# W1's load and its turning moved behind the first chunk's gathers and between its first-layer products

**Trace summary.** How to read it: one execution, slowest core, us unless ns; L and a number is a source line. 1 busy time by engine, 2 the same in 40 slices (tenths; PEclk the granted TensorE clock), 3 DMA queues, 4 the chain that set the end, 5 groups by cost and what they waited for, 6 DMA issues and landing times.

```text
span 774.4 us, 12159 instructions
## 1 busy us (share of the span) xinstructions
PE 709.6 (92%) x3432; PEld 509.5 (66%) x3432; DVE 647.9 (84%) x1665; ACT 432.5 (56%) x1403; POOL 226.6 (29%) x247
## 2 busy tenths in 40 slices
PE   2778998989899999999989999899989999998977
PEld 0355666756677876666766777666767787666756
DVE  2568999999998779989998669999999759999970
ACT  2243666665664546665655446656666436666741
POOL 6761434034603216031710504303641000110100
PEclk9998999999999999999999999999999999999989
DMA  6420000000000000000000000000000000000000
GB/s 207 138 80 2 5 2 4 0 3 3 4 1 3 3 0 6 1 3 2 7 2 1 8 1 4 3 1 4 5 3 1 1 1 2 0 2 1 0 1 0
DMA packets 7819, 9.96 MB, mean 13 GB/s; under 512 B 3915, under 2 KB 6715, under 8 KB 7366
## 3 DMA queue, kind: packets, MB, share of 16 engines
q1 hardware_dynamic: 2630, 7.86, 2.9%
q0 software_dynamic: 5120, 1.29, 1.9%
HBM read 9.13 MB, written 0.00 MB: 12 GB/s over the span
## 4 chain that ended last, share of the span: by engine, by line
PE 59%; DVE 24%; issue 10%; POOL 5%; ACT 1%; DVEq 1%; DMA 1%; SPq 0%; ACTq 0%; POOLq 0%
DVE sums L564 11%; PE x_ps L673 11%; PE v_ps L648 7%; PE v_ps L649 6%; PE v_ps L650 6%; PE a_ps L648 5%; PE a_ps L649 5%; PE a_ps L650 5%; PE s_ps L699 5%; PE s_ps L780 4%; POOL e_first L299 3%; POOL e_sb L317 2%; DVE sums L510 2%; PE pair_ps L757 2%; DVE scaled L502 2%
## 5 line engine op out<-in xcount | busy, mean ns | idle before, releaser
L441 ACT ACTIVATE scaled<-a_ps,x0c 128x128 f32<-128x128 f32 x1216 | 349.6, 369 | 288.7 <-PE a_ps L650 287.8
L564 DVE SCALAR_TENSOR_TENSOR sums<-v_ps,x0c,sums 128x128 f32<-128x128 f32 x1024 | 287.2, 343 | 64.2 <-PE v_ps L650 63.5
L648 PE MATMUL v_ps<-w_hi,x_hi 128*128 128x512 f32 x320 | 188.8, 590 | 15.7 <-DVE sums L564 15.5
L317 POOL DMA_INDIRECT e_sb<-in_tables,ids_now x140 | 151.8, 1084 | 40.6 <-issue 38.6
L333 POOL TENSOR_TENSOR diag_sb<-x0c,eye_sb 128x320 f32<-128x320 f32 x64 | 51.3, 804 | 374.4 <-PE s_ps L780 374.0
L673 PE MATMUL x_ps<-z_sb,w_sb 117*128 117x512 f32 (+1 forms) x210 | 111.5, 612 | 20.9 <-DVE e_parts L462 10.5
L650 PE MATMUL v_ps<-w_hi,x_lo 128*128 128x512 f32 x320 | 127.5, 398 | 0.0
L649 PE MATMUL v_ps<-w_lo,x_hi 128*128 128x512 f32 x320 | 127.4, 398 | 0.0
L648 PE MATMUL a_ps<-w_hi,x_hi 128*128 128x512 f32 (+1 forms) x320 | 124.0, 387 | 0.0
L649 PE MATMUL a_ps<-w_lo,x_hi 128*128 128x512 f32 (+1 forms) x320 | 123.5, 386 | 0.0
L650 PE MATMUL a_ps<-w_hi,x_lo 128*128 128x512 f32 (+1 forms) x320 | 123.2, 385 | 0.0
(11 more groups left out here) (78 smaller groups left out, 631.6 us busy)
## 6 DMA issues: line engine op xcount, KB each, us to landing
w_sb<-in_w SPq DMA_DIRECT2D x1, 2496.0 KB
e_sb<-in_tables,ids_now POOLq DMA_INDIRECT x140
s_sb<-in_w SPq DMA_DIRECT2D x2, 1024.0 KB, 7.8
wt_sb<-in_wt SPq DMA_DIRECT2D x1, 768.0 KB
s_sb<-in_w SPq DMA_DIRECT2D x1, 512.0 KB
wt_sb<-in_wt SPq DMA_DIRECT2D x1, 512.0 KB
w_raw<-in_w0a SPq DMA_DIRECT2D x1, 409.5 KB
w_raw<-in_w0b SPq DMA_DIRECT2D x1, 409.5 KB
```

Of the source, the lines that this page charges most:

```text
L317: pool.indirect_dma_start(out=e_sb[0:rows, i, :], out_offset=None, in_=tables, in_offset=bass.IndirectOffsetOnAxis(ap=ids_now[0:rows, 0, i ...
L441: last = nc.scalar.activation(scaled[:, s % 2, i, j, :], a_ps[n % 2][:, j * MAPS:(j + 1) * MAPS], ACT.Copy, scale=x0c[:, k % 4, s, lo + j: ...
L564: nc.vector.scalar_tensor_tensor(out=sums[:, s % 2, j, :], in0=v_ps[n % 2][:, j * MAPS:(j + 1) * MAPS], scalar=x0c[:, k % 4, s, lo + j:lo ...
L648: nc.tensor.matmul(to, high, w_high, start=True, stop=False)
```

**Timings so far.**

| | before |
|---|---|
| time, median of 3 runs | 776.8 us (775.51 to 777.07) |
| the profiled execution | 776.26 us, its span 774.4 us |
| mean granted TensorE clock | 0.987 |
| PE busy | 709.6 us (92%) |
| VectorE busy | 647.9 us (84%) |
| ScalarE busy | 432.5 us (56%) |
| GpSimd busy | 226.6 us (29%) |

**Reference program.**

```python
e = jnp.stack([tbl_0[ids[:, 0]], ..., tbl_38[ids[:, 38]]], axis=1)      # (512, 39, 16), gathered rows
x0 = xk = e
for W in (f0, f1, f2):                                                  # (39*39, 128), (128*39, 128), (128*39, 128)
    b, f, d = x0.shape
    g = xk.shape[1]
    z = jnp.einsum('bfd,bgd->bfgd', x0, xk).reshape(b, f * g, d)
    cur = jnp.einsum('bpd,pm->bmd', z, W)
    outs.append(cur)
    xk = cur
z = jnp.sum(jnp.concatenate(outs, axis=1), axis=-1)                     # (512, 384)
h = jnp.concatenate([z, dense_ctx], axis=1)                             # (512, 400)
h = jnp.maximum(h @ W_top1 + b_top1, 0.0)
h = jnp.maximum(h @ W_top2 + b_top2, 0.0)
y = h @ W_top3
```

**Change tried.** W1's three loads are issued after those of W0 and the ids, behind a wait for the first chunk's ten gathers. Its pieces were turned, rounded and lowered before the first chunk (pieces 0 and 1) and behind its first layer (piece 2). Now TensorE turns piece 0 after the fifth of the seven first-layer products of the first chunk, and pieces 1 and 2 behind the slot k = -1, that is behind the turning of the second chunk; ScalarE and VectorE have the same places. The 16 matmuls of a piece (32x32 each) are issued with row group and column group both changing from one to the next, so that all four banks are complete with the last four matmuls. The second layer's first group waits for all three pieces.

```diff
--- before.py
+++ after.py
@@ -222,12 +222,15 @@
             return not isinstance(t, int) or 0 <= 4 * t + k < CHUNKS
-        def slots(eng, one, first=None):
+        def slots(eng, one, first=None, second=None):
             one(0, -2)
             if first:
                 first()
-            for k in range(-1, PER_BT + 1):
+            one(0, -1)
+            if second:
+                second()
+            for k in range(PER_BT + 1):
                 one(0, k)
             with eng.Fori(1, B // BT - 1) as t:
                 for k in range(1, PER_BT + 1):
@@ -257,12 +260,14 @@
             sp.dma_start(sel_sb[:, 0:SEL_F], sel.bitcast(bf16)[:, 0:SEL_F]).then_inc(consts_in, 16)
             sp.dma_start(sel_sb[:, SEL_3:SEL_COLS], sel.bitcast(bf16)[:, SEL_3:SEL_COLS]).then_inc(consts_in, 16)
             sp.dma_start(eye_sb[:, :], eye_mask).then_inc(consts_in, 16)
-            for p, (lo, hi) in enumerate(W1_PIECES):
-                sp.dma_start(s_sb[:, GG * lo:GG * hi, :], w1[:, GG * lo:GG * hi, :]).then_inc(w1_in[p], 16)
             sp.dma_start(w0_raw[:, 0, :, :], w0a).then_inc(w0_in, 16)
             sp.dma_start(w0_raw[:, 1, :, :], w0b).then_inc(w0_in, 16)
             sp.dma_start(ids_sb[:, :, :], ids).then_inc(ids_in, 16)
             sp.dma_start(table_rows_sb[:, :, :], table_rows).then_inc(ids_in, 16)
+            sp.wait_ge(first_in[0], 16 * FQ)
+            for p, (lo, hi) in enumerate(W1_PIECES):
+                sp.dma_start(s_sb[:, GG * lo:GG * hi, :], w1[:, GG * lo:GG * hi, :]).then_inc(w1_in[p], 16)
             sp.wait_ge(first_in[1], 16 * FQ)
             sp.dma_start(w2_sb[:, :, :], w2).then_inc(late_in, 16)
             sp.dma_start(wt1_sb[:, :, :], wt1).then_inc(late_in, 16)
@@ -364,8 +369,6 @@
                                          w1_banks[r][:, 0:(hi - lo) * MAPS].rearrange("p (i m) -> p i m", m=MAPS),
                                          ACT.Copy).then_inc(w1_hi_ready, 1)
-            round_w1(0)
-            round_w1(1)
             turn_out(0)
             def slot(t, k):
@@ -443,7 +446,11 @@
                                                         scale=x0c[:, k % 4, s, lo + j:lo + j + 1])
                         last.then_inc(scaled_ready, 1)
-            slots(act, slot, lambda: round_w1(2))
+            def rest_of_w1():
+                round_w1(1)
+                round_w1(2)
+            slots(act, slot, lambda: round_w1(0), rest_of_w1)
         @block.vector
         def _(dve):
@@ -485,8 +492,6 @@
                                             w1_hi[:, 4 * lo + r:4 * hi:4, :].bitcast(fp32),
                                             ALU.subtract).then_inc(w1_lo_ready, 1)
-            low_w1(0)
-            low_w1(1)
             dve.wait_ge(pads_ready, 4)
             split_first(0)
             dve.wait_ge(w0_in, 32)
@@ -585,10 +590,14 @@
                     dve.wait_ge(pair_done, i + 1)
                     nc.vector.tensor_tensor(z_first[0:rows, i, :], first_banks[i % 2][0:rows, :],
                                             a_sb[0:rows, :], ALU.mult).then_inc(z0_ready, 1)
+                low_w1(0)
                 split_first(1)
+            def rest_of_w1():
+                low_w1(1)
                 low_w1(2)
-            slots(dve, slot, first_pairs)
+            slots(dve, slot, first_pairs, rest_of_w1)
         @block.tensor
         def _(pe):
@@ -610,22 +619,25 @@
             def turn_w1(p):
                 lo, hi = W1_PIECES[p]
                 pe.wait_ge(w1_in[p], 16)
                 raw = s_sb[:, GG * lo:GG * hi, :].rearrange("p (i j) m -> p i j m", j=GG)
-                for r in range(4):
-                    if p > 0:
-                        pe.wait_ge(w1_lo_ready, 4 * (p - 1) + r + 1)
-                    rows = slice(32 * r, 32 * r + 32)
-                    for j in range(GG):
+                for n in range(GG):
+                    for r in range(4):
+                        if p > 0 and n == 0:
+                            pe.wait_ge(w1_lo_ready, 4 * (p - 1) + r + 1)
+                        j, rows = (r + n) % GG, slice(32 * r, 32 * r + 32)
                         mm = nc.tensor.matmul(w1_banks[r][32 * j:32 * j + 32, 0:(hi - lo) * MAPS]
                                               .rearrange("p (i m) -> p i m", m=MAPS),
                                               eye_sb[rows, 32 * r:32 * r + 32], raw[rows, :, j, :],
                                               start=True, stop=True)
-                    mm.then_inc(w1_turned, 1)
-
-            turn_w1(0)
-            turn_w1(1)
+                        if n == GG - 1:
+                            mm.then_inc(w1_turned, 1)
             turn_first(0)
             def x0t_events(t, k):
@@ -733,9 +745,8 @@
                     if exists(t, k):
                         s, i = h // GROUPS, h % GROUPS
                         n = HALVES * k + h
-                        if isinstance(t, int) and t == 0 and k == 0 and s == 0:
-                            piece = [p for p, (lo, hi) in enumerate(W1_PIECES) if 2 * i + 2 <= hi][0]
-                            pe.wait_ge(w1_lo_ready, 4 * piece + 4)
+                        if isinstance(t, int) and t == 0 and n == 0:
+                            pe.wait_ge(w1_lo_ready, 4 * len(W1_PIECES))
                         if h == 0:
                             pe.wait_ge(x1_lo_ready, 4 * t + k + 1)
                         if not isinstance(t, int) or HALVES * 4 * t + n >= 2:
@@ -800,9 +811,14 @@
                     pe.wait_ge(z0_ready, i + 1)
                     nc.tensor.matmul(x1_ps[:, :], w0_sb[0:rows, i, :], z_first[0:rows, i, :],
                                      start=(i == 0), stop=(i == T0 - 1)).then_inc(x1_step, 1)
+                    if i == T0 - 3:
+                        turn_w1(0)
+            def rest_of_w1():
+                turn_w1(1)
                 turn_w1(2)
-            slots(pe, slot, first_pairs)
+            slots(pe, slot, first_pairs, rest_of_w1)
 # ---- launch: one core; the host only orders the weights' rows and gives constants of the shapes ----
```

**Estimate beforehand.** It took the start to be a one-core chain from first gathers to the second layer's first group: 9.6 us later, less 3.63 of standstill and 1.5 for the clock, +4.5 us, 781.3 us, range 778.0 to 784.5.

**Outcome.** Run time went up by 1.1%.

| | before | after |
|---|---|---|
| time, median | 777.95 us (10 runs, 775.51 to 778.32) | 786.86 us (9 runs, 781.88 to 788.87) |
| ratio to before, 95% interval | | 1.0112 (1.0089 to 1.0134) |
| the profiled execution | 776.26 us, span 774.4 us | 785.26 us, span 783.4 us |
| mean granted TensorE clock in it | 0.987 | 0.978 |

The change costs 8.9 us, 1.1%. The forecast of 781.3 us had the direction right and the size half of what was measured; the time lies above its range.

The account below looks back on a forecast made before the run.

Parts of the forecast that it names:

- The front of the chain gains nothing, the split starts at 18.78 us again.: First chunk's split: nothing is removed ahead of it, as GpSimd's issue paces the gathers; start stays at 18.78 us.
- Piece 0 holds VectorE until about 36.5 us, and piece 1 can begin at 39.5.: After the fifth first-layer product: piece 0 from about 31.9 us, then about 3 us of second-chunk work.
- Pieces 1 and 2 follow and the first group starts at 47.1 us, 9.6 later.: Before the second layer: piece 1 takes 2.0 + 0.6 + 2.6 us, piece 2 about 2.5; first group 9.6 us later.
- VectorE's 3.63 us of standstill vanish.: Before 57.01 us: VectorE's wait for the next pair's gathers goes, taking 3.63 us off the delay.
- With the standstill goes the half-clock stretch behind it, and 1.5 us are given back.: From 57 to 63 us: the 0.72 clock recovers, worth 1.7 us at most, entered as 1.5 us back.
- 6.0 before the gift: Delay left from the first group's 9.6 us after the 3.63 us standstill, before the clock's 1.5 us.
- Strongest way to the other side: the denser start holds the clock.: At the start: full clock worth 5.1 us, four-corner turning 2.5 us cheaper, ending at 775.2 us; faster given 0.06.

**Why the prediction was wrong.**

The main cause: pieces 0 and 1 of W1 had been turned, rounded and subtracted while the first gathers ran, at no cost. The change puts them between the first layer and the first group of the second layer, as a relay in which TensorE, ScalarE and VectorE wait for each other. The first group starts at 47.92 us instead of 37.47; VectorE's standstill of 3.63 us for the next pair's gathers takes up part of the 10.45 us. TensorE, busy for 0.96 of the 3.9 us from 34.5 to 38.4, is then granted half clock from 38.4 to 52.2 us (0.51, before 0.88). With these two pieces and the loads at the start again and the rest of the change kept, the kernel took 776.25 us, against 778.28 before; with the loads alone put back it took 787.71 us, so it is the two pieces. The change took 786.86 us, where the kernel before took 777.95. With the relay kept and TensorE kept busy by idle matmuls, the median was 781.45 us, 5.2 us above the run without the relay and 5.4 us below the change.

The forecast was a rise of 4.5 us. The step that failed is its entry for the clock: it gave 1.5 us back for the clock's recovery where idle time goes, and put nothing for the clock that falls in the idle time which the relay makes.

- *The front of the chain gains nothing, the split starts at 18.78 us again.* Wrong by 0.9 us: it started at 17.88. Little of it survived: piece 0's turning, forecast at about 31.9 us, began at 31.57, since the first products' matmuls kept to their slow pace until about 28 us in both kernels (a pair of them took 1.91 us, later 1.02).
- *Piece 0 holds VectorE until about 36.5 us, and piece 1 can begin at 39.5.* Right with some luck (35.97 and 39.40). The forecast's own terms, 31.9 + 2.0 + 0.6 + 2.6, give 37.1. And the 2.0 us from a piece's first matmul to ScalarE's first copy were read at the slow pace of the start (a matmul took 1.10 us); at 31.57 us a matmul took 0.62 us and the stretch 1.3.
- *Pieces 1 and 2 follow and the first group starts at 47.1 us, 9.6 later.* Right in mechanism and nearly in size: 47.92, 10.45 later. The two pieces took 8.5 us instead of 7.6, at half clock, where a matmul of piece 1 took 1.06 us; with the clock held it took 0.62, and the two pieces 7.3. A pure delay by copies of ScalarE that took 7.2 us, in place of the relay, gave 785.43 us, so it is mainly the delay that counts and not the work on W1.
- *VectorE's 3.63 us of standstill vanish.* Right: the next pair's split has no idle time before it any more. The forecast called the first chunk's path the chain; before, the chain ran through GpSimd's gathers up to 54.7 us and the first chunk had these 3.63 us to spare, which the forecast entered rightly. That this room is real shows in the other direction too: a start 3.4 us later than before, with only the last piece behind the first layer, ended no later than before.
- *With the standstill goes the half-clock stretch behind it, and 1.5 us are given back.* This gift came: from 57 to 63 us the clock was 1.00 (before 0.72). The second layer's sub-blocks, four to a chunk, show it: from the second to the third the distance from the kernel before fell from 10.8 to 5.6 us, by 5.2, of which the standstill is 3.6, which leaves 1.6. But it was the only entry for the clock. At the third sub-block the run with TensorE kept busy was 2.5 us ahead of the change; that is what the half clock from 38.4 us cost up to there. A half-clock stretch near 80 us (0.77 from 75 to 90 us, before 0.89) came with +2.5 us by the fifth sub-block, and the last MLP with +1.3 us. The forecast's 6.0 before the gift, plus 0.8 for the later start, is 6.8 us; the profiled execution lost 9.0, so 2.2 us net were taken where 1.5 were to be given.
- *Strongest way to the other side: the denser start holds the clock.* The reverse took place. The start is less dense for TensorE, and that could be read from the forecast's own terms: 2.6 us of subtraction and 0.6 of copying per piece are time in which TensorE has little in its program.

The Trainium skill, in "TensorE: Matmul & The Clock Gate", section "HAM oscillation — how this bites in real kernels", says that idle gaps of TensorE throttle it, so that the next burst starts cold. By that rule the traces agree: TensorE was busy 0.96 of 3.9 us, then came 0.51; with it busy 3.43 of 3.9 us, 1.00.

What stays open is how much of the half clock near 80 us and at the end belongs to the change. One execution of the change with the loads early had the half clock of the start and none near 80 us; it took 781.1 us, near the forecast and 6.6 under its median. It had taken 21.2 us from the third to the fifth sub-block, where the change took 24.7. From 76 to 80 us TensorE was busy for 1.68 us in both, so the busy time alone doesn't tell them apart. The nine runs of the change span 7.0 us, the ten of the kernel before 2.8. The kernel before has such stretches too, a shorter one near 80 us and others at the end (0.83 from 745 to 750 us, 0.50 from 750 to 755), and the run with TensorE kept busy had one near 80 us in its profiled execution. The medians count them in; what triggers one rather than the other wasn't tried. So the 5.4 us that idle matmuls took off the median are 2.5 us of the start's half clock, seen in the traces, and a rest whose cause isn't shown.

**What to carry to other kernels.**

Preparation of weights that fits under the first gathers is free; behind the first layer each piece costs its whole round through three engines, and a standstill elsewhere repays it only once (here 3.6 us). When a change makes TensorE wait, enter the clock twice in the sum: what the idle time that goes gives back (here 1.6 us), and what the idle time that comes will take (here 2.5 us by the third sub-block, and more in later stretches that vary from run to run). If a relay can't be moved, idle matmuls in TensorE's gaps held the clock and took 5.4 us off the median, but only where TensorE's pace reaches the end; in the kernel before, 8 of the same matmuls did nothing, since VectorE waited 1.3 us longer for its gathers.

**What the runs showed of the hardware.**

- The granted clock of the windows says nothing of TensorE's pace at the start. In the kernel before, the two halves of a first-layer product took 1.91 us at 25.26 us and 1.02 us at 28.80, and the windows give 1.00 for both stretches:

```profile
25.26 1.91 PE L801 MATMUL x_ps<-z_first,w_sb 117*128 117x512 f32 x2
...
28.80 1.02 PE L801 MATMUL x_ps<-z_first,w_sb 117*128 117x512 f32 x2
```

  The trace's clock records begin only at 28.1 us (after: 28.3), and the windows count the time ahead of the first record as full speed. The pace says half clock until then: a bf16 product of 512 columns took 0.63 us at 23.64 us, as at 39.62 us under a recorded 0.50, and 0.38 us at 29.66. The Trainium skill warns in "TensorE: Matmul & The Clock Gate", section "Seeing it yourself", that the clock's trace events are unreliable; here, from the first record on, the durations of these products agree with them (0.63 us under 0.50, 0.38 under 1.00).
- The order of sixteen 32x32 matmuls over the array made no difference to their rate: a whole piece took 2.0 us to ScalarE's first copy with the row group held, and 2.1 us (9.75 to 11.89) with the corners in turn, both at the slow pace of the start. At the full pace of 31.57 us the corners took 1.3 us. What the order changed was when a bank is complete, by 2 us for the piece behind.
- A standstill costs more than itself: with the first group 3.4 us later and no standstill, the third sub-block began 2.1 us earlier than in the kernel before, whose clock was 0.60 from 58 to 62 us, behind a stretch with TensorE busy 1.58 of 5.80 us. With the standstill made 1.3 us longer by a faster start, the clock was 0.50 from 57 to 63 us, and the third sub-block began 1.2 us later than before.
